# Both relus of the next unit ahead of both normalisations of this one

### Which function is being tuned?

```python
scores = x.mean(axis=1) @ router_w + router_b
top1 = jnp.argmax(scores, axis=-1)
support = jnp.einsum('bnh,bhk->bnk', x, expert_w[top1])
out = jnp.einsum('bnm,bmk->bnk', adj, support)
s, ss = segment sums over top1 of out and of out * out
mean = s / cnt; var = ss / cnt - mean * mean
y = (out - mean[top1]) * rsqrt(var[top1] + 1e-5) * gamma[top1] + beta[top1]
x = _layernorm(x + relu(y), axis=-1)
```

### What does the change do?

In each step of the tail ScalarE went relu, normalise, relu, normalise: piece 0 of the next unit, half 0 of this one, piece 1, half 1. Now it goes relu, relu, normalise, normalise. The last cycle gets the same order. Instructions, operands and semaphores are the same.

```diff
                     for s in range(SLOTS):
                         for h in range(2):
                             relu_piece(i + (s + 1) // SLOTS, (s + 1) % SLOTS, h)
+                        for h in range(2):
                             normalise_and_store(i * SLOTS + (2 + s), s, h, i * (2 * SLOTS) + (2 * s + h))
                 i = CYCLES - 1
                 for s in range(SLOTS):
+                    if s + 1 < SLOTS:
+                        for h in range(2):
+                            relu_piece(i, s + 1, h)
                     for h in range(2):
-                        if s + 1 < SLOTS:
-                            relu_piece(i, s + 1, h)
                         normalise(i * SLOTS + 2 + s, s, h)
```

### What did one profiled run look like?

One profiled execution on the slowest core, in us unless ns is written; L12 is line 12 of the kernel. 1 busy time (PEld: TensorE's weight loads), 2 busy tenths in 40 slices (PEclk: granted clock), 3 DMA queues, 4 the chain that ended last, 5 costly groups with the idle time before them and its releaser, 6 DMA issues.

```text
span 2908.7 us, 37120 instructions
## 1 busy us (share of the span) xinstructions
PE 2647.2 (91%) x11843; PEld 2214.6 (76%) x11843; DVE 2521.5 (87%) x2819; ACT 1666.8 (57%) x1825; POOL 201.8 (7%) x283
## 2 busy tenths in 40 slices
PE   8999999999999999999999999999999999444444
PEld 7888888888888888888888888888888887444343
DVE  8998989898989898989898988989898987877777
ACT  4454554555454655465546464555555556777776
POOL 1000000000000000000000000000000001111111
PEclk9999999999999999999999999999999999676766
DMA  6645454455545454545454545454554535999997
GB/s 196 160 151 126 150 119 155 115 173 115 173 110 149 131 158 123 138 137 136 139 127 151 119 149 128 139 125 151 118 169 115 159 116 237 388 427 427 427 427 323
DMA packets 192333, 528.97 MB, mean 182 GB/s; under 512 B 15986, under 2 KB 77618, under 8 KB 160562
## 3 DMA queue, kind: packets, MB, share of 16 engines
q1 hardware_dynamic: 156898, 341.46, 35.2%
q0 software_dynamic: 18432, 67.12, 12.6%
q10 hardware_dynamic: 16976, 120.07, 10.0%
HBM read 398.56 MB, written 130.02 MB: 182 GB/s over the span
## 4 chain that ended last, share of the span: by engine, by line
PE 84%; DVE 7%; ACT 5%; issue 2%; POOL 1%; DMA 1%; ACTq 0%; SPq 0%; DVEq 0%; POOLq 0%
PE acc L430 83%; DVE x_piece L1066 3%; ACT x_piece L700 3%; DVE ln_stats L1069 2%; PE acc L509 1%; ACT out L679 1%; ACT out_piece L679 1%; ACT zT L679 1%; POOL ln_mean_etc L407 1%; DMA l<-in_x 1%; ACTq L253 0%; DVE ln_mv L1074 0%; POOL ln_mean_etc L410 0%; DVE l L761 0%; DVE ln_mean_etc L1079 0%
## 5 line engine op out<-in xcount | busy, mean ns | idle before, releaser
L430 PE MATMUL acc<-t_hi,s_hi 128*128 128x512 f32 x3584 | 1394.8, 389 | 0.4 <-DVE t_lo L801 0.4
L430 PE MATMUL acc<-t_lo,s_hi 128*128 128x512 f32 x3584 | 1394.3, 389 | 0.0
L430 PE MATMUL acc<-t_hi,s_lo 128*128 128x512 f32 x3584 | 1394.2, 389 | 0.0
L430 PEld LDWEIGHTS acc<-t_hi,s_hi 128*128 128x128 f32 x3584 | 672.7, 188 | 141.3 <-DVE t_lo L801 0.8
L430 PEld LDWEIGHTS acc<-t_hi,s_lo 128*128 128x128 f32 x3584 | 672.7, 188 | 139.7
L430 PEld LDWEIGHTS acc<-t_lo,s_hi 128*128 128x128 f32 x3584 | 672.7, 188 | 139.4
L798 DVE TENSOR_TENSOR s_lo<-l,s_hi 128x1024 fp32r<-128x1024 f32 x384 | 467.7, 1218 | 234.8 <-ACT s_hi L555 233.7
L555 ACT ACTIVATE s_hi<-l 128x1024 fp32r<-128x1024 f32 x384 | 404.6, 1054 | 334.4 <-PE acc L430 322.2
L574 ACT ACTIVATE t_hi<-zT 128x1024 fp32r<-128x1024 f32 x192 | 201.4, 1049 | 121.3 <-DVE zT L761 121.3
L745 DVE STREAM_TRANSPOSE adjT<-adj_raw 128x1024 f32<-128x1024 f32 x120 | 258.1, 2151 | 0.0
L574 ACT ACTIVATE t_hi<-adjT 128x1024 fp32r<-128x1024 f32 x192 | 201.7, 1051 | 87.3 <-DVE adjT L761 86.2
(11 more groups left out here) (112 smaller groups left out, 1935.1 us busy)
## 6 DMA issues: line engine op xcount, KB each, us to landing
out<-in_x POOLq DMA_DIRECT2D x128, 512.0 KB, 5.4
l<-in_L_gnn_expert_w SPq DMA_DIRECT2D x64, 1024.0 KB, 5.3
x_piece<-in_x SPq DMA_DIRECT2D x64, 1024.0 KB, 27.5
l<-in_x SPq DMA_DIRECT2D x63, 1024.0 KB, 6.1
adj_raw<-in_adj SPq DMA_DIRECT2D x480, 128.0 KB, 4.1
outT_scratch<-out ACTq DMA_DIRECT2D x60, 1024.0 KB, 4.9
out_y<-x_piece ACTq DMA_DIRECT2D x52, 1024.0 KB, 8.9
zT<-outT_scratch SPq DMA_DIRECT2D x20, 1024.0 KB, 28.8
```

Source lines behind the costliest of these rows:

```text
L430: last = pe.matmul(acc[bank_set][:, i, :], st[q][:, t, rows], mv[q][:, t, :], start=(first and t == 0 and n == 0), stop=(close and t == 1 ...
```

### How long did it take before?

| | |
|---|---|
| median of 3 runs | 2911.03 us |
| the profiled execution, its time and its span | 2910.42 us, 2908.7 us |
| busy share of the span: PE, DVE, ACT, POOL | 91%, 87%, 57%, 7% |
| 2640 to 2680 us, busy: PE, DVE, ACT, POOL | 20.03, 31.15, 29.41, 4.85 us |
| the same stretch: DMA share, rate | 1.01, 427 GB/s |
| 2500 to 2850 us: SyncE's waits for stores of y ahead of x loads | 179.7 us in 36 waits, the longest 9.1 us |

### Faster or slower?

The kernel needs nearly the same time, 0.48% less.

The kernel after takes 2896.86 us (median of 6 runs, 2896.25 to 2897.86), the kernel before 2910.99 us beside it. The ratio is 0.9952, 95% interval 0.9941 to 0.9962: 14.1 us or 0.5% faster. The profiled execution took 2896.99 us with a span of 2895.3 us, 13.4 us less than before.

What follows compares the result with a forecast made beforehand. It took full DMA at 427 GB/s, 14.7 us a unit, to bound the kernel once the loads' lead was gone. The last first add moving from 2889.55 to 2881, 19.2 us before the end, gains 8.5 us: 2902.5 us, range 2895 to 2909.

Steps and rivals of the forecast that it cites:

- the second relu stands behind the normalisation: In the tail, VectorE waits 2.69 us of each 13.96 us unit for the turn, behind relu and half 0's normalisation.
- 1.9 us a unit are to be had from the engines: In the tail, ScalarE would need some 12.0 us a unit against 13.96, saving 1.9 us over about 28 units.
- the 50 forecast: Gain over about 28 tail units by the engines alone, some 50 us, which the prediction did not expect to get.
- DMA is full and the saving only uses up a lead: In the tail, 6.29 MB a unit take 14.7 us at 427 GB/s; faster engines only use up loads that ran ahead.
- the last loads land at 2880: Near the end, the full DMA rate holds until 2880, where the last loads land; 4.9 MB of stores are left.
- the last unit's first add, once the lead is gone, starts as soon as they have: In the last unit, the first add starts once x has landed, put at 2881 instead of 2889.55.
- 19.2 us follow the last first add: At the end of the tail, the span ends 19.2 us after the last unit's first add.
- 8.5 us of gain: At the end of the tail, the last unit's first add at 2881 gains 8.5 us, giving 2902.5 us.
- The slower rival: In the last 200 us, ScalarE's waits delay stores and loads; DMA 8% lower costs 16 us, 2919; slower by over 0.2%: 0.05.

### Why was the prediction right in direction and range, and where its sum failed?

**The main cause.** The change takes the normalisation of half 0 from ahead of the second relu, on which the turn of the next unit and VectorE's first add wait. That cuts a unit from 13.96 to about 11.8 us. But a unit moves 6.29 MB, and DMA, full at 427 GB/s, needs 14.7 us for them. So the faster engines can only use up the loads that ran ahead, and the end moves by DMA time that stood empty before, nearly all of it at the end: an estimated 21 us in the tail of the kernel before, 7 us after. The number that shows the cause: with seven eighths of the scratch loads left out in the loop, the new order takes 2848.42 us, 62.5 us under the kernel before, and the old order with the same small loads takes 2910.67 us, no change at all. Of some 62 us that the engines can save, 48 were held back by DMA and 14.1 were left.

**That the second relu stands behind the normalisation, and that 1.9 us a unit are to be had from the engines.** Right, and slightly low. ScalarE's unit was forecast at 12.0 us and measured 11.7 to 11.8: eight relu instructions in one go take 5.75 us, not twice 2.93, and the two hand-overs at a store, where ScalarE waits for its own last write, 0.63 and 0.67 us, not 0.7. The engines alone would give 62.5 us with small loads, against the 50 forecast; in the last cycle, where SyncE issues the stores and ScalarE has no hand-over, the step from unit to unit is 11.2 us.

**That DMA is full and the saving only uses up a lead.** Right. The kernel after ran at 11.8 us a unit to about 2630 us, was then 26.7 us ahead, and from there on went at 14.8 us a unit with ScalarE waiting up to 6.1 us for scratch loads. 6.29 MB at 426 GB/s are 14.8 us. The Trainium skill, in DMA: Bandwidth & Descriptors, section "Where 436 GB/s comes from", gives a ceiling of 435 GB/s for the 16 ports that the DMA engines of a core share, and says that for transfers between HBM and SBUF, the memory on the core, the HBM side, about 358 GB/s for a core, is what binds. The trace agrees with the ceiling and not with the 358: between 2640 and 2835 us both the kernel before and the one after moved 426 to 427 GB/s, and the measurement decides. The Trainium skill says in the same page, section "Issuing engines are not separate DMA queues", that DMAs issued by different engines run on the same 16 DMA engines. The trace agrees: between 2500 and 2850 us of the kernel after, SyncE's queue held 67.0% and ScalarE's 34.1% of the engines' time, 101% in sum.

**That the last loads land at 2880, that the last unit's first add, once the lead is gone, starts as soon as they have, and so at 2881.** This is the step that failed, in both parts. I took the end of the full DMA rate for the landing of the last load. These rows show the landing: the issue of the last load of x in SyncE's timeline (start us, us) and its row in the DMA view (KB each, median us from the start of the issue to landing), in the kernel before:

```profile
2836.91 6.08 SPq L318 DMA_DIRECT2D x_piece<-in_x  x1
```

```profile
x_piece<-in_x SPq DMA_DIRECT2D x1, 1024.0 KB, 29.7
```

And in the kernel after:

```profile
2835.29 6.07 SPq L318 DMA_DIRECT2D x_piece<-in_x  x1
```

```profile
x_piece<-in_x SPq DMA_DIRECT2D x1, 1024.0 KB, 29.7
```

So it landed at 2866.6 us before and at 2865.0 us after; what kept DMA full up to 2880 were stores queued behind it. In the kernel before the data was there 23 us ahead of the last first add, not 10. Nor did any more store get ahead of the last loads: the 52 stores of ScalarE were issued before it in both kernels, and SyncE issues its 12 behind its loads in both.

In the kernel after the last first add came at 2870.90, 10 us before the forecast and 5.9 us after the landing, with no idle time of VectorE before it. The load did not release it. The last time that ScalarE waited for a load was at the relu of the fourth unit from the end; the next relu, and all after it, had its data in time:

```profile
2830.34 5.75 ACT L679 ACTIVATE out_piece<-out_piece,shift,scale 128x512 f32<-128x512 f32 x8 [2.73 <-DMA out_piece<-outT_scratch]
...
2840.52 5.74 ACT L679 ACTIVATE out_piece<-out_piece,shift,scale 128x512 f32<-128x512 f32 x8
```

The first add of this fourth unit from the end came at 2837.31, and three steps of 11.2 us at VectorE's own pace lead to 2870.90. Loads caught up there because the stores of the last cycle stand behind them: the second scratch pieces of the last four units landed at 2830.2, 2840.2, 2850.1 and 2860.0 us, 9.9 us apart (a unit's loads alone, 4.19 MB at 427 GB/s, take 9.8 us), against 14.8 us a unit further up.

**That 19.2 us follow the last first add.** Wrong by 5.2 us, the other way. It is 24.4 us in the kernel after. From the last first add to the issue of the last store are 14.9 us in both kernels, but the stores had piled up: from 2870 on DMA ran for another 19 us at 427 GB/s, 8.1 MB, and the last store landed behind them. DMA issues of y's last store, in the kernel before from 2903 to 2906 us:

```profile
out_y<-x_piece SPq DMA_DIRECT2D x1, 1024.0 KB, 3.8
```

And in the kernel after from 2885 to 2887 us:

```profile
out_y<-x_piece SPq DMA_DIRECT2D x1, 1024.0 KB, 9.0
```

9.0 - 3.8 is the whole 5.2 us. The forecast was 8.5 us of gain; 10.1 us more came from the earlier add and 5.2 us were lost at the last store, which makes 13.4 in the span, and 14.1 in the medians. The two errors partly cancel. With the first alone the time would have been about 2892, an estimate from these rows, and outside the range of 2895 to 2909. That 2896.86 us lies inside it is in part luck.

**Where in the kernel the gain arises.** The new order in the last cycle alone took 2901.17 us (9.7 us faster), in the loop alone 2900.73 us (10.2 us faster), and 19.9 is more than the 14.1 of both. Both parts go for the same slack at the end. In the last cycle alone the loads are in time, all five steps count in full (13.18 to 11.2 us each), and the span ends 19.2 us after the last add. With the loop reordered too, that add comes 9.1 us earlier still, and 5.2 of them go to the queue of stores. How much less the stores would cost if they were spread otherwise over the queues wasn't tried.

**The slower rival.** Stores held back by ScalarE's wait for scratch pieces did not empty DMA: it stayed at 1.01 and 426 GB/s through 2640 to 2835 us. In that stretch loads landed 35 to 40 us (medians) after their issue, so there were always loads in the queue.

### What carries over to other kernels?

When the engines wait only for one another and DMA is nevertheless full, take the bytes of a unit over the measured rate as a second pace beside the engines' own. If it is the longer one, as 14.8 against 13.96 us here, faster engines buy only the DMA time that stands empty, here about 21 us by the bytes of the tail over the full rate, of which 13.4 were gained. Read when the last load lands from its issue and its time to landing, not from where the DMA rate falls, since stores queued behind it keep the rate up. On an engine that executes in order, put what releases the other engines (the relu, for the next unit's turn) ahead of what only feeds a store (the normalisation).

### What did the runs show of the hardware that was not expected?

- The time to landing depends on the queue. A store of 1 MiB landed 3.8 us after its issue with DMA idle. Beside full DMA, between 2500 and 2850 us of the kernel before, stores from ScalarE's queue landed after 8.9 us (median of 47), and the first three that SyncE issued behind its loads after 26.4 us; the longest, in the kernel after, took 27.8 us.
- The DMA share is not the rate. With small scratch loads, whose rows are 1 KB, the share was 0.91 at 340 GB/s and 0.99 at 383 GB/s; with the full loads it was 1.01 at 427. A share near 1 by itself does not say how many bytes are left to gain.
